# One loop over all middle quads, with the deciding of the bins under a condition in its body

## The chip, the cores and the metric

The kernel runs on one NeuronCore of a Trainium2 chip. The metric is the device time of one execution in microseconds (us); the kernel before has a median of 3551.32 us over 3 runs (3550.63 to 3552.33). One more execution was recorded by the hardware profiler; its trace is what the rows below come from.

TensorE (PE) multiplies matrices, its weight loads are listed apart as PEld. VectorE (DVE), ScalarE (ACT) and GpSimd (POOL) compute on tiles, SyncE (SP) issues the transfers between the memory of the chip and the on-chip buffers. Each engine has its own instruction stream and its own sequencer, which reads the stream and hands work to the engine; the streams meet only at semaphores. Register arithmetic, branches and waits are done by the sequencer alone; the rows call it DVEq, ACTq and SPq.

## The reference, cut to what matters

```python
bin_size = 256 // NUM_BINS                       # 1
dominant = _histc_argmax(x)                      # per image and channel: the fullest of 256 bins
pixel_bins = jnp.floor(x / bin_size).astype(jnp.int32)
att = (pixel_bins != dominant[:, :, None, None]).astype(x.dtype)
a = jnp.einsum('bchw,oc->bohw', att, conv1_w) + conv1_b[None, :, None, None]
a = jax.nn.relu(_bn(a, bn1_gamma, bn1_beta, bn1_mean, bn1_var))
a = jnp.einsum('bchw,oc->bohw', a, conv2_w) + conv2_b[None, :, None, None]
a = jax.nn.sigmoid(_bn(a, bn2_gamma, bn2_beta, bn2_mean, bn2_var))
return x * a
```

`x` is 16 images of 64 channels of 256 by 256 pixels in float32. For every channel of every image a histogram of 256 bins is counted and its fullest bin taken. Then each pixel becomes 0 where it lies in that bin and 1 elsewhere, two small layers across the channels make one number between 0 and 1 out of the 64, and `x` is scaled by it.

## The kernel before, in words

The work is a pipeline of two halves. The first counts histograms: a step loads 4 channels of two groups (`x1`), ScalarE turns them into integers (`quanta`, line 299; `high`, line 308; `low`, line 332), VectorE splits these into a high and a low part (lines 441, 443, 454) and writes one-hot bytes (`onehot_h`, `onehot_l`, line 375: eight and four instructions a step), and TensorE multiplies them into `counts` (line 496). ScalarE copies the counts out (`raw`, line 289), TensorE sums the diagonal (`diag`) and, every second step, the totals of a duet of steps (line 520), and VectorE copies those to `sums` (line 413). The second half applies the result to the image before: load `x2`, compare with the bin on ScalarE and VectorE (`att`, lines 322 and 465), first layer (`pre`, line 535), relu (`hidden`, line 281), second layer (`logit`, line 550), sigmoid (`gate`, line 273), product (`x`, line 392), store.

An image takes 16 steps (`ITEMS`), four quads of four steps (`STEPS`, `QUADS`). One step of the loops holds the pieces of both halves, each at its own lag (`L_LOAD1` to `L_OUT`), so that in a middle step every engine does one piece of each kind. Between two images, when the last totals of an image are in `sums`, VectorE decides the bins: lines 418 to 435, a chain of six kinds of small instructions that ends in `edge`, which the `att` activations of ScalarE (line 322) wait for through `s_edge`. That decision stands in the second step of the second quad of an image.

The order on each engine is the order of the code; there is no scheduler. `quads` drives SyncE, ScalarE and VectorE: the function `body` writes the instructions of one quad, and a `Fori` makes a loop of the hardware out of what is written in it. Each of the three engines has its own copy of the loop and its own counter. For the middle images (2 to 15) there is an outer loop over images; its body holds quad 0, quad 1 with the decision, and an inner loop that runs twice, for quads 2 and 3 (lines 73 to 78). TensorE is driven by `pairs`, which has loops of its own over pairs of steps.

Written out, the outer loop of VectorE is 354 instructions long (the inner loop 115 of them), that of ScalarE 309 (inner 103), that of SyncE 210 (inner 74), register arithmetic, waits and branches counted.

Of the kernel before, what the change touches and what calls it, by code (L numbers as in the profile page):

```python
# [6 lines left out]
P = 128  # L7
# [4 lines left out]
QUADS = 4  # L12
ITEMS = STEPS * QUADS
# [14 lines left out]
DUETS = ITEMS // 2  # L28
R = DUETS * CH
SLOTS = 2  # L30
TROWS = SLOTS * SLOT
# [16 lines left out]
class Quad:  # L48


    def __init__(self, o, rep, image=None):
        self.o, self.rep, self.image = o, rep, image

    def count(self, step, lag):
        return self.o * STEPS + (step - lag)
# [8 lines left out]
def quads(eng, images, body):  # L64
    total = images * QUADS
    body(Quad(0, 0))
    body(Quad(1, 1))
    with eng.Fori(2, QUADS + 1) as q:
        body(Quad(q, 2))
    body(Quad(5, 5, 1))  # L70
    body(Quad(6, 6))
    body(Quad(7, 7))
    if images > 2:
        with eng.Fori(2, images) as n:
            body(Quad(n * QUADS, 2 * QUADS))
            body(Quad(n * QUADS + 1, 2 * QUADS + 1, n))
            with eng.Fori(2, QUADS) as q:
                body(Quad(n * QUADS + q, 2 * QUADS + 2))
    body(Quad(total, total))
    body(Quad(total + 1, total + 1, images))  # L80
    with eng.Fori(total + 2, total + QUADS + 1) as q:
        body(Quad(q, total + 2))
    body(Quad(total + QUADS + 1, total + QUADS + 1))
# [34 lines left out]
def build(nc, x, w1t, w2r, par, keys_in, sel_in, gather_in, out, bin_scale):  # L118
    fp32, bf16, fp16 = mybir.dt.float32, mybir.dt.bfloat16, mybir.dt.float16
    fp8, u16, i16, i32 = mybir.dt.float8e5, mybir.dt.uint16, mybir.dt.int16, mybir.dt.int32  # L120
    ALU, ACT, AX = mybir.AluOpType, mybir.ActivationFunctionType, mybir.AxisListType
    ds = bass.ds

    images = x.shape[0] // C
    n1 = images * ITEMS
    ctx = ExitStack()
    with ctx:
# [17 lines left out]
        sums = sb("sums", [P, R, NL * 4], fp32)  # L145
# [193 lines left out]
        def _(dve):  # L339
            V = nc.vector  # L340
# [29 lines left out]
            def by_part(t, a):  # L370
                return t[0:TROWS, :, :].rearrange("p r (n a) -> p a r n", a=2)[:, a]
# [5 lines left out]
            def body(oc):  # L377
                o = oc.o
                for j in range(STEPS):
                    hot, hist, late = oc.exists(j, L_ONEHOT, n1), oc.exists(j, L_HIST, n1), oc.exists(j, L_LATE, n1)  # L380
                    prep, conv, last = oc.exists(j, L_PREP, n1), oc.exists(j, L_CONV, n1), oc.exists(j, L_OUT, n1)
                    decide = oc.image is not None
                    if hot:
                        ih, bh = oc.count(j, L_ONEHOT), (j - L_ONEHOT) % 2
                    if prep:
                        ip, bp = oc.count(j, L_PREP), (j - L_PREP) % 2

                    def product(s, lag):
                        e, k = oc.count(j, lag), buf2(j, lag)
                        dve.wait_ge(s_gate, e * 2 + (s + 1))  # L390
                        cols = x2[k][:, SUB * s:SUB * (s + 1)]
                        V.tensor_tensor(cols, cols, gate[s][:, :], ALU.mult).then_inc(s_product, 1)  # L392

                    def high_words(first, end):
                        for w in range(first, end):
                            shifted(words(onehot_h[bh], NH)[:, w], high[bh][:, :], 6 - w, 0x4040)

                    def low_words(first, end):
                        for n in range(first, end):
                            ins = shifted(words(onehot_l[bh], NL)[:, n], low[bh][:, :], 4 - LOWS[n], 0x5050)  # L400
                        return ins

                    if hot:
                        dve.wait_ge(s_high, ih + 1)
                        if oc.at_least(j, L_ONEHOT, 2):
                            dve.wait_ge(s_hist, ih * 2 - 2)
                        high_words(0, 4)
                    if j % 2 == 1 and oc.exists(j, L_TOTALS, n1):
                        d = o * 2 + (j - L_TOTALS) // 2
                        dve.wait_ge(s_totals, d + 1)  # L410
                        if oc.at_least(j, L_TOTALS, 2):
                            dve.wait_ge(s_sums, d)
                        V.tensor_copy(sums[0:TROWS, ds(((d + DUETS) % DUETS) * CH, CH), :],
                                      totals[0:TROWS, 0:64].rearrange("p (r k) -> p r k", r=CH)).then_inc(s_sums, 1)
                    if decide and j == 1:
                        dve.wait_ge(s_sums, oc.image * DUETS)
                        for a, unit in ((0, 64.0), (1, 256.0 * 1024.0)):
                            V.scalar_tensor_tensor(
                                out=by_part(sums, a), in0=by_part(sums, a), scalar=unit, in1=by_part(keys, a),
                                op0=ALU.mult, op1=ALU.add).then_inc(s_key, 1)  # L420
                        dve.wait_ge(s_key, oc.image * 2)
                        V.tensor_reduce(best[0:TROWS, :], sums[0:TROWS, :, :], axis=AX.X, op=ALU.max).then_inc(s_best, 1)
                        dve.wait_ge(s_best, oc.image)
                        V.transpose(turned[:, :], best[:, :]).then_inc(s_turned, 1)
                        dve.wait_ge(s_turned, oc.image)
                        V.tensor_reduce(kmax[:, :], turned[:, :].rearrange("r (s m) -> r s m", s=SLOTS),
                                        axis=AX.X, op=ALU.max).then_inc(s_kmax, 1)
                        dve.wait_ge(s_kmax, oc.image)
                        V.tensor_scalar(kbin[:, :], kmax[:, :], 255, 255, ALU.bitwise_and, ALU.bitwise_xor)\
                            .then_inc(s_kbin, 1)  # L430
                        dve.wait_ge(s_kbin, oc.image)
                        if oc.rep > QUADS + 1:
                            dve.wait_ge(s_halves, oc.image * ITEMS - ITEMS)
                        for q in range(P // R):
                            V.tensor_scalar(edge[R * q:R * (q + 1), :], kbin[:, q % 2:q % 2 + 1], -2.0, -0.5,  # L435
                                            ALU.mult, ALU.add).then_inc(s_edge, 1)
                    if prep:
                        dve.wait_ge(s_quanta, ip + 1)
                        if oc.at_least(j, L_PREP, 2):
                            dve.wait_ge(s_onehots, ip - 1)  # L440
                        V.tensor_scalar(low[bp][:, :], quanta[:, :].bitcast(u16), 0x780, 0x800,  # L441
                                        ALU.bitwise_and, ALU.bitwise_or).then_inc(s_lowbits, 1)
                        V.tensor_scalar(quanta[:, :].bitcast(u16), quanta[:, :].bitcast(u16), 11, None,  # L443
                                        ALU.logical_shift_right).then_inc(s_field, 1)
                    if hot:
                        high_words(4, 6)
                    if last:
                        product(1, L_OUT)
                    if hot:
                        high_words(6, NH)  # L450
                    if prep:
                        dve.wait_ge(s_mask, ip + 1)
                        dve.wait_ge(s_field, ip + 1)
                        V.tensor_tensor(high[bp][:, :], high[bp][:, :], quanta[:, :].bitcast(u16),  # L454
                                        ALU.logical_shift_left).then_inc(s_high, 1)
                    if conv:
                        product(0, L_CONV)
                    if hot:
                        dve.wait_ge(s_low, ih + 1)
                        low_words(0, 2)  # L460

                    if oc.exists(j, L_HALVES, n1):
                        e, a = oc.count(j, L_HALVES), att[(j - L_HALVES) % 2]
                        dve.wait_ge(s_halves, e + 1)
                        V.tensor_scalar(a[:, :], a[:, :].bitcast(u16), 1.0, None, ALU.is_gt).then_inc(s_att, 1)  # L465
                    if hot:
                        low_words(2, NL).then_inc(s_onehots, 1)
                    if late:
                        i, b = oc.count(j, L_LATE), (j - L_LATE) % 2
                        dve.wait_ge(s_big, i + 1)  # L470
                        V.scalar_tensor_tensor(out=parts[b][:, :, SMALL], in0=diag[:, 0:DCOLS], scalar=-8192.0,
                                               in1=parts[b][:, :, BIG], op0=ALU.add, op1=ALU.subtract)\
                            .then_inc(s_small, 1)
# [148 lines left out]
```

## Time and profile before

| | |
|---|---|
| median of 3 runs | 3551.32 us (3550.63 to 3552.33) |
| the profiled execution | 3549.78 us |
| its span, first to last instruction | 3548.0 us |
| granted TensorE clock, mean | 0.969 |
| busy: PE / DVE / ACT | 3109.2 / 3318.9 / 3311.1 us |
| bytes moved | 807.5 MB |

The span ends some 2 us short of the profiled execution's own time. In the rows, a line such as L375 is line 375 of the kernel, "issue" as a releaser means that the engine waited for nothing that the profile shows, and a number in brackets is the idle time of the engine ahead of that instruction.

### The profile page before, as it was taken

What the parts mean: (1) busy time and instruction counts of PE and PEld (TensorE: products, weight loads), DVE (VectorE), ACT (ScalarE), POOL (GpSimd) and SP (SyncE); (2) the same over time, 40 slices, a digit from 0 to 9 for tenths busy, and PEclk for the clock granted to TensorE, in tenths of its full rate; (3) what the DMA queues carried; (4) which work ended last, traced back from release to release, by engine and by line L of the source; (5) the groups of instructions that cost most, each with busy time, mean ns of one, the idle gap of its engine ahead of it and who ended that gap; (6) DMA issues with size and microseconds to landing.
All of it is one profiled execution on the core that took longest, in us unless ns stands there. A gap on an engine that the chain in (4) does not pass through costs nothing.

```text
span 3548.0 us, 185871 instructions
## 1 busy us (share of the span) xinstructions
PE 3109.2 (88%) x80896; PEld 2415.5 (68%) x80896; DVE 3318.9 (94%) x5166; ACT 3311.1 (93%) x2818; POOL 0.9 (0%) x5
## 2 busy tenths in 40 slices
PE   6889899899989988998998989988999898989955
PEld 5867677777767677676776767766777676767711
DVE  8989999999999999999999999999999999999832
ACT  6779999999999999999999999999999999999966
POOL 0000000000000000000000000000000000000000
PEclk9999999999999999999999999999999999999976
DMA  3368888888888888888888888888888888888787
GB/s 126 107 185 237 241 243 229 240 242 228 248 235 236 240 238 243 229 246 240 232 242 236 245 229 238 233 239 243 224 245 242 237 231 237 246 228 243 207 216 180
DMA packets 259084, 807.52 MB, mean 228 GB/s; under 512 B 29280, under 2 KB 29408, under 8 KB 226144
## 3 DMA queue, kind: packets, MB, share of 16 engines
q1 hardware_dynamic: 258912, 805.92, 79.4%
q14 instruction: 148, 1.21, 0.1%
q8 instruction: 24, 0.39, 0.0%
HBM read 537.37 MB, written 268.44 MB: 227 GB/s over the span
## 4 chain that ended last, share of the span: by engine, by line
DVE 33%; issue 23%; PE 22%; ACT 20%; ACTq 1%; DVEq 1%; DMA 0%; SPq 0%
DVE onehot_h L375 11%; PE counts L496 10%; DVE onehot_l L375 8%; ACT gate L273 7%; PE pre L535 6%; PE logit L550 5%; ACT att L322 5%; ACT hidden L281 4%; DVE high L454 3%; DVE x L392 3%; DVE att L465 3%; ACT raw L289 2%; DVE low L441 2%; DVE quanta L443 2%; ACT high L308 1%
## 5 line engine op out<-in xcount | busy, mean ns | idle before, releaser
L496 PEld LDWEIGHTS counts<-onehot_l,onehot_h 128*128 128x128 fp8e5 x65536 | 1950.9, 98 | 216.4 <-issue 209.6
L496 PE MATMUL counts<-onehot_l,onehot_h 128*128 128x64 fp8e5 x65536 | 2011.9, 193 | 47.4 <-DVE onehot_l L375 34.9
L375 DVE TENSOR_SCALAR onehot_h<-high 128x2048 uint16<-128x2048 uint16 x2048 | 1292.6, 683 | 36.1 <-issue 30.0
L535 PE MATMUL pre<-att,w_part 64*64 64x512 bf16 x6144 | 468.6, 409 | 368.2 <-DVE att L465 367.3
L392 DVE TENSOR_TENSOR x<-x,gate 128x1024 f32<-128x1024 f32 x512 | 624.1, 1219 | 155.5 <-ACT gate L273 147.4
L281 ACT ACTIVATE hidden<-pre,norm 128x1024 f32<-128x1024 f32 x512 | 688.4, 1345 | 77.4 <-PE pre L535 76.2
L273 ACT ACTIVATE gate<-logit,norm 128x1024 f32<-128x1024 f32 x512 | 689.6, 1347 | 22.5 <-PE logit L550 22.2
L375 DVE TENSOR_SCALAR onehot_l<-low 128x2048 uint16<-128x2048 uint16 x1024 | 658.2, 686 | 0.0
L550 PE MATMUL logit<-hidden,w 64*64 64x512 f32 x4096 | 579.2, 634 | 3.7 <-ACT gate L273 1.4
L322 ACT ACTIVATE att<-x,edge 128x2048 int16<-128x2048 f32 x256 | 551.4, 2154 | 0.5 <-DVE edge L435 0.5
L332 ACT ACTIVATE low<-low 128x2048 uint16<-128x2048 bf16 x256 | 528.9, 2066 | 0.0
L299 ACT ACTIVATE quanta<-x 128x2048 int16<-128x2048 f32 x256 | 525.3, 2052 | 1.9 <-DVE high L454 1.8
L308 ACT ACTIVATE high<-x 128x2048 uint16<-128x2048 f32 x256 | 523.8, 2046 | 0.4 <-DVE onehot_l L375 0.4
L535 PEld LDWEIGHTS pre<-att,w_part 64*64 64x64 bf16 x6144 | 157.5, 110 | 492.7 <-issue 439.4
L289 ACT ACTIVATE raw<-counts 128x512 f32<-128x512 f32 x512 | 377.0, 736 | 118.0 <-PE counts L496 106.1
L454 DVE TENSOR_TENSOR high<-high,quanta 128x2048 uint16<-128x2048 uint16 x256 | 310.3, 1212 | 0.4 <-ACT high L308 0.4
L550 PEld LDWEIGHTS logit<-hidden,w 64*64 64x64 f32 x4096 | 170.3, 142 | 99.4 <-issue 33.5
L508 PEld LDWEIGHTS diag<-raw,sel 128*32 128x32 f32 x4096 | 99.4, 108 | 196.4 <-issue 110.1
L465 DVE TENSOR_SCALAR att<-att 128x2048 bf16<-128x2048 uint16 x256 | 175.8, 687 | 11.3 <-ACT att L322 11.3
L441 DVE TENSOR_SCALAR low<-quanta 128x2048 uint16<-128x2048 uint16 x256 | 174.0, 680 | 3.2 <-ACT quanta L299 2.7
L443 DVE TENSOR_SCALAR quanta<-quanta 128x2048 uint16<-128x2048 uint16 x256 | 174.2, 681 | 0.0
L508 PE MATMUL diag<-raw,sel 128*32 128x128 f32 x4096 | 170.5, 281 | 1.0 <-issue 1.0
(29 smaller groups left out, 359.9 us busy)
## 6 DMA issues: line engine op xcount, KB each, us to landing
x<-in_x SPq DMA_DIRECT2D x256, 1024.0 KB, 5.7
x<-in_x SPq DMA_DIRECT2D x512, 512.0 KB, 6.4
out_y<-x SPq DMA_DIRECT2D x1024, 256.0 KB, 4.2
keys<-in_keys SPq DMA_DIRECT2D x1, 256.0 KB, 2.7
sel<-in_sel SPq DMA_DIRECT2D x1, 128.0 KB, 2.5
w_rest<-in_w1t SPq DMA_DIRECT2D x1, 32.0 KB, 1.9
w<-in_w SPq DMA_DIRECT2D x1, 32.0 KB, 2.0
x<-in_gather SPq DMA_DIRECT2D x1, 32.0 KB, 3.6
```

The lines of the kernel that those rows point to most:

```text
L273: A.activation(gate[s][:, :], logit[:, :], ACT.Sigmoid, scale=norm[:, 5:6], bias=norm[:, 1:2]).then_inc(s_gate, 1)
L281: A.activation(hidden[s][:, :], pre[:, :], ACT.Relu, scale=norm[:, 4:5], bias=norm[:, 0:1]).then_inc(s_hidden, 1)
L289: A.activation(raw[b][:, HCOLS * h:HCOLS * (h + 1)], counts[h][:, :], ACT.Copy).then_inc(s_raw, 1)
L299: A.activation(quanta[:, :], src, ACT.Copy, scale=128.0 * bin_scale, bias=-0.5)\
L308: A.activation(high[b][:, :], src, ACT.Sign, scale=-1.0, bias=255.0 + 2.0 ** -16)\
L322: A.activation(att[(j - L_HALVES) % 2][:, :].bitcast(i16), x2[k][:, :], ACT.Identity, scale=2.0, bias=edge[:, 0:1]).then_inc(s_halves, 1)
L332: A.activation(low[b][:, :], low[b][:, :].bitcast(bf16), ACT.Copy, scale=2.0 ** 111)\
L375: return V.tensor_scalar(dst, src.rearrange("p (t u) -> p t u", u=U), abs(by), mask, op, ALU.bitwise_and)
L392: V.tensor_tensor(cols, cols, gate[s][:, :], ALU.mult).then_inc(s_product, 1)
L496: last = T.matmul(counts[h][:, WN * g:WN * (g + 1)], oh[:, WM * at:WM * (at + 1)], ol[:, WN * at:WN * (at + 1)], start=t % PACK == 0, stop ...
L535: last = T.matmul(pre[C * k:C * (k + 1), 512 * side:512 * (side + 1)], w_part[n][rows, :], att[b][rows, SUB * s + 512 * k:SUB * s + 512 * ...
L550: last = T.matmul(logit[C * side:C * (side + 1), 512 * k:512 * (k + 1)], w2[rows, :], hidden[s][rows, 512 * side:512 * (side + 1)], start= ...
```

## The change

SyncE, ScalarE and VectorE run all 56 quads of the middle images in one loop with one body. The counter is the quad's number `q`. The image whose bins are decided is `(q - 1) // QUADS`, the image before it `(q - QUADS - 1) // QUADS`, and the decision runs where `q % QUADS == 1`. On VectorE it stands under a condition of the hardware; on ScalarE the wait for `s_edge` is now made in every quad, where it had been in one of four. Nothing is changed in TensorE's stream, in the arithmetic on tiles or in the transfers.

```diff
--- before.py
+++ after.py
@@ -48,8 +48,10 @@
-    def __init__(self, o, rep, image=None):
-        self.o, self.rep, self.image = o, rep, image
+    def __init__(self, o, rep, image=None, before=None, within=None):
+        self.o, self.rep, self.image, self.within = o, rep, image, within
+        self.before = image - 1 if before is None and image is not None else before
@@ -71,11 +73,8 @@
     if images > 2:
-        with eng.Fori(2, images) as n:
-            body(Quad(n * QUADS, 2 * QUADS))
-            body(Quad(n * QUADS + 1, 2 * QUADS + 1, n))
-            with eng.Fori(2, QUADS) as q:
-                body(Quad(n * QUADS + q, 2 * QUADS + 2))
+        with eng.Fori(2 * QUADS, total) as q:
+            body(Quad(q, 2 * QUADS, (q - 1) // QUADS, (q - QUADS - 1) // QUADS, q % QUADS == 1))
@@ -391,28 +390,7 @@
-                    if decide and j == 1:
+                    def decision():
                         dve.wait_ge(s_sums, oc.image * DUETS)
...
                         dve.wait_ge(s_kbin, oc.image)
                         if oc.rep > QUADS + 1:
-                            dve.wait_ge(s_halves, oc.image * ITEMS - ITEMS)
+                            dve.wait_ge(s_halves, oc.before * ITEMS)
...
+                    if decide and j == 1:
+                        if oc.within is None:
+                            decision()
+                        else:
+                            with dve.If(oc.within):
+                                decision()
```

VectorE, the end of the loops over the middle images, before. L77 is the inner loop's end, L74 the outer's:

```order
L375 TENSOR_SCALAR onehot_l<-low 128x256x8 x2
L471 SCALAR_TENSOR_TENSOR parts<-diag,parts 128x128
L77 REGISTER_ALU
L77 COMPARE_AND_BRANCH
L74 REGISTER_ALU
L74 COMPARE_AND_BRANCH
```

And now, where L76 is the only loop:

```order
L374 TENSOR_SCALAR onehot_l<-low 128x256x8 x2
L477 SCALAR_TENSOR_TENSOR parts<-diag,parts 128x128
L76 REGISTER_ALU
L76 COMPARE_AND_BRANCH
L374 TENSOR_SCALAR onehot_h<-high 128x256x8 x4
```

The branch from the end of an image back to its first quad (L74) is gone. It went back over 354 instructions; the one that is left goes back over 131.

VectorE, the decision in the second step of a quad, before (in the second quad's own copy of the body):

```order
L412 REGISTER_ALU
L413 COPY sums<-totals 32x64
L416 REGISTER_ALU
L418 SCALAR_TENSOR_TENSOR sums<-sums,keys 32x256 x2
L421 REGISTER_ALU
L422 TENSOR_REDUCE best<-sums 32x32
L424 STREAM_TRANSPOSE turned<-best 32x32
L426 TENSOR_REDUCE kmax<-turned 32x2
L429 TENSOR_SCALAR kbin<-kmax 32x2
L433 ISA
L435 TENSOR_SCALAR edge<-kbin 32x1 x4
L441 TENSOR_SCALAR low<-quanta 128x2048
```

And now, in the only body:

```order
L441 COMPARE_AND_BRANCH
L394 ISA
L396 SCALAR_TENSOR_TENSOR sums<-sums,keys 32x256 x2
L399 REGISTER_ALU
L400 TENSOR_REDUCE best<-sums 32x32
L402 STREAM_TRANSPOSE turned<-best 32x32
L404 TENSOR_REDUCE kmax<-turned 32x2
L407 TENSOR_SCALAR kbin<-kmax 32x2
L411 ISA
L413 TENSOR_SCALAR edge<-kbin 32x1 x4
L441 UNCONDITIONAL_BRANCH
L447 TENSOR_SCALAR low<-quanta 128x2048
```

The small instructions stand as they stood. Ahead of them are a register operation and a compare-and-branch that every quad passes, and behind them a branch to what follows; the two ISA rows are register arithmetic, now with divisions in it.

ScalarE, ahead of the `att` activation of the second step, before (in a quad of the inner loop):

```order
L281 ACTIVATE hidden<-pre,norm 128x1024
L273 ACTIVATE gate<-logit,norm 128x1024
L317 ISA
L321 ISA
L322 ACTIVATE att<-x_0,edge 128x2048
```

And now:

```order
L280 ACTIVATE hidden<-pre,norm 128x1024
L272 ACTIVATE gate<-logit,norm 128x1024
L316 ISA
L318 ISA
L320 ISA
L321 ACTIVATE att<-x_0,edge 128x2048
```

One piece of register arithmetic with a wait on `s_edge` has come in.

## Rows read from the trace of the kernel before

**Rows 1.** Line 471 of VectorE, once a step; count, ns min/median/max, first and last start.

```profile
L471 DVE SCALAR_TENSOR_TENSOR parts<-diag,parts x7: 299/300/304, 879.2 to 956.1; 128x128 f16<-128x128 f32 x7
```

**Rows 2.** Line 332 of ScalarE, once a step, the same stretch.

```profile
L332 ACT ACTIVATE low<-low x7: 1961/2104/2247, 876.9 to 953.5; 128x2048 uint16<-128x2048 bf16 x7
```

**Rows 3.** Windows: one image, and a stretch 11 us behind its outer back branch.

```profile
core 0: us, PE busy (x) PEld busy (x) DVE busy (x) ACT busy (x) POOL busy (x), PEclk, DMA share, GB/s
768.15:979.88 211.73, 191.46 (x5058) 149.73 (x5056) 207.01 (x323) 205.90 (x177) 0.00 (x0) 0.98 0.83 238
783.60:787.00 3.40, 3.19 (x22) 1.03 (x23) 3.40 (x7) 3.08 (x3) 0.00 (x0) 0.50 0.97 251
```

**Rows 4.** Line 74, the outer loop: its first sequencer instruction on VectorE, whole run.

```profile
L74 DVEq FUSED_REGOPS  x14: 74/74/87, 345.5 to 3105.9; - x14
```

**Rows 5.** Line 74 at one outer back branch, window 764 to 773.

```profile
L74 ACTq COMPARE_BRANCH  x1: 50/50/50, 764.8 to 764.8; - x1
L74 DVEq COMPARE_BRANCH  x1: 63/63/63, 768.1 to 768.1; - x1
L74 SPq COMPARE_BRANCH  x1: 50/50/50, 768.4 to 768.4; - x1
L74 SPq FUSED_REGOPS  x1: 65/65/65, 768.7 to 768.7; - x1
L74 ACTq FUSED_REGOPS  x1: 78/78/78, 770.3 to 770.3; - x1
L74 DVEq FUSED_REGOPS  x1: 74/74/74, 772.0 to 772.0; - x1
```

**Rows 6.** Timeline of VectorE across that branch: start us, us, engine, line.

```profile
769.95 0.29 DVE L471 SCALAR_TENSOR_TENSOR parts<-diag,parts 128x128 f16<-128x128 f32 x1
772.24 2.50 DVE L375 TENSOR_SCALAR onehot_h<-high 128x2048 uint16<-128x2048 uint16 x4 [1.99 <-issue]
...
794.37 1.23 DVE L392 TENSOR_TENSOR x<-x,gate 128x1024 f32<-128x1024 f32 x1 [0.78 <-ACT gate L273]
```

**Rows 7.** Line 375 of VectorE: what its engine sat idle for ahead of it.

```profile
  issue: 30.0, 13
```

**Rows 8.** Timeline of ScalarE behind the same branch.

```profile
770.38 0.60 ACT L289 ACTIVATE raw<-counts 128x512 f32<-128x512 f32 x1 [0.76 <-issue]
```

**Rows 9.** Line 77, an inner back branch, window 712 to 718.

```profile
L77 ACTq COMPARE_BRANCH  x1: 45/45/45, 713.4 to 713.4; - x1
L77 ACTq FUSED_REGOPS  x1: 74/74/74, 713.7 to 713.7; - x1
L77 DVEq COMPARE_BRANCH  x1: 63/63/63, 716.7 to 716.7; - x1
L77 DVEq FUSED_REGOPS  x1: 70/70/70, 717.0 to 717.0; - x1
```

**Rows 10.** Timeline of VectorE across that inner branch.

```profile
718.69 0.30 DVE L471 SCALAR_TENSOR_TENSOR parts<-diag,parts 128x128 f16<-128x128 f32 x1
718.89 2.49 DVE L375 TENSOR_SCALAR onehot_h<-high 128x2048 uint16<-128x2048 uint16 x4
```

**Rows 11.** Line 413 of VectorE in an inner quad, window 680 to 684.

```profile
L413 DVEq FUSED_REGOPS  x1: 136/136/136, 681.5 to 681.5; - x1
L413 DVE COPY sums<-totals x1: 205/205/205, 682.8 to 682.8; 32x64 f32 x1
```

**Rows 12.** Timeline of VectorE at a decision and behind it.

```profile
839.57 0.20 DVE L413 COPY sums<-totals 32x64 f32<-32x64 f32 x1
...
842.74 0.69 DVE L441 TENSOR_SCALAR low<-quanta 128x2048 uint16<-128x2048 uint16 x1
...
862.20 1.22 DVE L392 TENSOR_TENSOR x<-x,gate 128x1024 f32<-128x1024 f32 x1 [0.86 <-ACT gate L273]
```

**Rows 13.** Transfers of the page: instructions fetched by the queue that serves the three engines.

```profile
q14 instruction: 148, 1.21, 0.1%
```

More of the change, by code:

```diff
@@ L392, in product @@
                         V.tensor_tensor(cols, cols, gate[s][:, :], ALU.mult).then_inc(s_product, 1)
+                    def decision():
+                        dve.wait_ge(s_sums, oc.image * DUETS)
+                        for a, unit in ((0, 64.0), (1, 256.0 * 1024.0)):
+                            V.scalar_tensor_tensor(
+                                out=by_part(sums, a), in0=by_part(sums, a), scalar=unit, in1=by_part(keys, a),
+                                op0=ALU.mult, op1=ALU.add).then_inc(s_key, 1)
+                        dve.wait_ge(s_key, oc.image * 2)
+                        V.tensor_reduce(best[0:TROWS, :], sums[0:TROWS, :, :], axis=AX.X, op=ALU.max).then_inc(s_best, 1)
+                        dve.wait_ge(s_best, oc.image)
+                        V.transpose(turned[:, :], best[:, :]).then_inc(s_turned, 1)
+                        dve.wait_ge(s_turned, oc.image)
+                        V.tensor_reduce(kmax[:, :], turned[:, :].rearrange("r (s m) -> r s m", s=SLOTS),
+                                        axis=AX.X, op=ALU.max).then_inc(s_kmax, 1)
+                        dve.wait_ge(s_kmax, oc.image)
+                        V.tensor_scalar(kbin[:, :], kmax[:, :], 255, 255, ALU.bitwise_and, ALU.bitwise_xor)\
+                            .then_inc(s_kbin, 1)
+                        dve.wait_ge(s_kbin, oc.image)
+                        if oc.rep > QUADS + 1:
+                            dve.wait_ge(s_halves, oc.before * ITEMS)
+                        for q in range(P // R):
+                            V.tensor_scalar(edge[R * q:R * (q + 1), :], kbin[:, q % 2:q % 2 + 1], -2.0, -0.5,
+                                            ALU.mult, ALU.add).then_inc(s_edge, 1)
                     def high_words(first, end):
@@ L415, in body @@
                     if decide and j == 1:
[L416 to L432, printed above, removed]
-                            dve.wait_ge(s_halves, oc.image * ITEMS - ITEMS)
-                        for q in range(P // R):
-                            V.tensor_scalar(edge[R * q:R * (q + 1), :], kbin[:, q % 2:q % 2 + 1], -2.0, -0.5,
-                                            ALU.mult, ALU.add).then_inc(s_edge, 1)
+                        if oc.within is None:
[3 more added lines that the diff above has]
+                                decision()
                     if prep:
```

## The prediction

> **What bounds the kernel now.** I read the views in this order: the share of busy time, the pitch of one step on the two engines that are nearly always busy, the windows of one image, and then every idle stretch inside it. In the table of before, VectorE and ScalarE are both busy for over 3300 of 3548 us. In undisturbed steps line 471 of VectorE comes every (956.1 - 879.2) / 6 = 12.82 us [rows 1], and line 332 of ScalarE every (953.5 - 876.9) / 6 = 12.77 us [rows 2]. So both engines run at the same pace, and neither has anything to give: what either loses, the other loses soon after. Sixteen such steps would be 16 x 12.82 = 205.1 us. An image takes 211.7 us in the window [rows 3], and (3105.9 - 345.5) / 13 = 212.3 us on the average over 13 of them [rows 4]. The 6.6 to 7.2 us between are what there is to win or to lose.
>
> Where do they go? First, the decision. It has a copy that starts at 839.57 where the next large instruction starts at 842.74 [rows 12]; the copy and the wait for it would take some 0.14 us by themselves, so the decision costs 3.0 us, and 0.86 us of waiting for ScalarE's `gate` follows at 862.20 [rows 12]. The steady steps have such a wait of about 0.09 us in every second step, so 0.8 us of it is an extra. Second, the end of the outer loop. The branch of line 74 stands on VectorE's sequencer at 768.1, and the first instruction at its target runs at 772.0 [rows 5]: 3.8 us in which the sequencer reads nothing. The engine still had work until 769.95 + 0.29, and then stood still for 1.99 us with nothing to wait for, "issue" [rows 6]. On ScalarE the same branch stands at 764.8 and its target at 770.3, 5.4 us, of which 0.76 us come through to the engine [rows 5, 8]. SyncE's branch takes only 0.3 us [rows 5]. The sum of the image is then 205.1 + 3.0 + 0.8 + 2.0 and about 0.8 to 1.0 that follows the branch, 211.7 to 211.9, which is the window.
>
> **What the change removes.** The branch of line 74 goes. It is taken 13 times in the run (14 images, and the last falls through). The idle time ahead of line 375 with "issue" as its releaser is 30.0 us in 13 times [rows 7], 2.3 us for one. Behind each comes 0.78 us of waiting for `gate` at 794.37 [rows 6], where VectorE meets a ScalarE that was held up itself. TensorE has a part in it: from 783.60 to 787.00 its granted clock is 0.50 [rows 3], the lower of the two levels (1.2 against 2.4 GHz), some 11 us after VectorE stood still and stopped feeding it. With it and smaller delays I count 0.9 us for one branch, 13 x 0.9 = 12 us. Both together are 30 + 12 = 42 us. There is a second way to count it. An image without the branch would be 205.1 + 3.0 + 0.8 = 208.9 us, and 13 x (212.3 - 208.9) = 44 us. The two agree; I take 42.
>
> What is late next, once this is gone, is the decision, as before: VectorE's chain of 3.0 us and the wait behind it. They stay.
>
> **What it puts in their place.** The loop's own branch is now taken 55 times instead of 14 + 13, over 131 instructions on VectorE, 104 on ScalarE, 74 on SyncE. The nearest row is the inner loop of before, which goes back over 115 and 103: VectorE's branch at 716.7 has its target at 717.0, ScalarE's at 713.4 at 713.7 [rows 9], and VectorE's engine has no idle time there, 718.69 + 0.30 against 718.89 (the ends overlap) [rows 10]. That is 0.3 us hidden by 2 us of work that is handed over already. So 28 further branches of this kind cost nothing. If the cover were gone, they would cost 28 x 0.3 = 8 us.
>
> The condition is two more sequencer instructions in each of 56 quads. It stands behind line 413, where the sequencer is least ahead: its register arithmetic runs at 681.5 + 0.14, the copy itself at 682.8 [rows 11], so 1.2 us of cover. A compare-and-branch of 0.063 us and what it takes to go on at the target, together 0.3 us [rows 9], and a modulo, at most the 0.14 us of the row that has one [rows 11], are under 0.5 us. The 42 quads without a decision pay nothing; without cover it would be 42 x 0.45 = 19 us. In the 14 with a decision the sequencer waits for the bins, and so the engine has no more than the four small `edge` instructions queued, some 0.7 us, when the branch behind them is read: 0.3 us against 0.7, hidden as well. What is not hidden is the division ahead of `edge`, at the price of such arithmetic less than 0.1 us: 14 x 0.05 = 0.7 us. A gain from any of these instructions is excluded, as they are all additions.
>
> The Trainium skill puts a price on these ("Advanced Engine Details and Errata", Control Flow Timing): some 51 ns for a branch and 108 ns for a compare-and-branch. The 0.063 us of the row for the second is smaller, and by the page's figures 56 x 0.108 + 14 x 0.051 = 6.8 us would be an estimate of the most that uncovered branches cost, against 0 in my sum.
>
> ScalarE has three pieces of register arithmetic ahead of `att` instead of two, about 0.05 us in each quad. Its instructions follow one another without a gap at 12.77 us a step [rows 2], so its sequencer is ahead too: nothing. SyncE's branches were short and stay so. The transfers are the same.
>
> **The sum.** The profiled execution took 3549.8 us, 1.8 us more than its span. 3549.8 - 42 + 0.7 = 3508.5. The median of the runs is 1.5 us above that execution: 3510 us, 1.2% faster.
>
> **The rivals.**
>
> *A. The new body is too long to be held (slower).* That the far branch stalls and the near one doesn't suggests that a sequencer holds only some stretch of its instructions and fetches the rest anew: the queue of fetches has 148 packets with 1.21 MB [rows 13], 8.2 KB each. VectorE's branch over 354 instructions stalls, ScalarE's over 309 too, SyncE's over 210 doesn't [rows 5], nor do 115 and 103 [rows 9]. VectorE's new body of 131 is longer than any loop of its own that ran without a stall, and its condition jumps forward as well. The point from which this decides lies between 115 and 354 for VectorE. If it is under 131, each of 55 branches costs what one of the 13 did, 42 / 13 = 3.2 us: 55 x 3.2 = 178 us come, 42 go, 3510 + 178 = 3688 us. Against it: SyncE's 210 without a stall. I give it 0.07.
>
> The Trainium skill has that rule ("Runtime: NRT & Kernel Launch", Instruction fetch mechanics): a taken branch whose target isn't in the window of two pages waits for a fetch of it. By the sizes on that page (16 KiB for 256 instructions) the window would be 512 instructions, in which branches over 354 and 309 would mostly have been hits; the rows show both as misses, so the window is shorter here. By the same sizes a packet of 8.2 KB would be 128 instructions, and 131 just over one, which would speak for this rival.
>
> *B. The covers are thinner than I think (smaller gain).* The condition costs 8 to 19 us, or the 12 us that follow the branch come back behind other instructions, as two engines at 12.77 and 12.82 us a step have little to catch up with. For it: the 1.2 us of cover are one row. Against it: the inner branch shows nothing on the engine. The time is 3510 + 8 to 3510 + 19, or 3522: 3518 to 3530. 0.11.
>
> *C. The period is held by something else (no change).* Were ScalarE or the transfers the ones that need 211.7 us for an image, VectorE would only wait elsewhere. ScalarE needs 16 x 12.77 = 204.3 and stands still for part of the decision; the engines of the transfers are busy for 0.83 [rows 3]. It would be 3549. 0.04.
>
> *D. More comes back (larger gain).* If ScalarE, no longer held up for 5.4 us once an image, is ahead when the decision comes, the 0.8 us behind it go as well: 14 x 0.8 = 11 us, 3499 us. 0.08.
>
> **How the numbers follow.** My forecast has 0.70. 3510 us is its time, its own range 3503 to 3518. The range of 8 in 10 is 3497 to 3526, with D and most of B. Less than 0.2% (7 us) is about what a measurement of this kernel can't tell from no change. Faster by more: the forecast, B and D, 0.70 + 0.11 + 0.08 = 0.89, less 0.01 for a B that eats all. Within: C and that, 0.05. Slower: A, 0.07.
>
> **What would show it.** VectorE's line of one-hot writes (375 before) has no more idle time with "issue" as releaser in the middle images. The new loop's branch has its target 0.3 us behind it, on all three engines, 55 times. An image is 208.9 us long, one stretch of half clock in it instead of two. The fetches fall well under 148. I am wrong if the idle time stands behind every quad (A), if VectorE is idle ahead of the instructions behind the condition (B), if the image remains at 211.7 us with longer waits for `gate` (C).

## The result and the profile after

The changed kernel takes 3512.93 us in the median of 5 runs (3510.12 to 3513.23), against 3551.32 us before (5 runs, 3550.63 to 3552.33): a ratio of 0.9892, 95% interval 0.9878 to 0.9905. That is 38.4 us less, 1.1%; 3510 us had been forecast. The profiled execution took 3510.12 us. Ratio and interval of an experiment below are taken in the same way, against runs of the kernel before made beside it.

The page of the kernel after, the span and then the busy time of each engine:

```profile
span 3508.3 us, 186305 instructions
PE 3090.4 (88%) x80896; PEld 2413.3 (69%) x80896; DVE 3316.9 (95%) x5166; ACT 3304.9 (94%) x2818; POOL 0.9 (0%) x5
```

The span is 39.7 us shorter. VectorE is busy 3316.9 us where it was busy 3318.9 us: its work is the same, and the idle time between is what went. The loop's branch on the three engines in one place (window 600 to 616; columns as in [rows 5], duration in ns, then the start in us):

```profile
L76 ACTq COMPARE_BRANCH  x1: 45/45/45, 604.3 to 604.3; - x1
L76 ACTq FUSED_REGOPS  x1: 68/68/68, 604.6 to 604.6; - x1
L76 DVEq COMPARE_BRANCH  x1: 56/56/56, 607.6 to 607.6; - x1
L76 DVEq FUSED_REGOPS  x1: 63/63/63, 607.9 to 607.9; - x1
L76 SPq COMPARE_BRANCH  x1: 54/54/54, 608.0 to 608.0; - x1
L76 SPq FUSED_REGOPS  x1: 56/56/56, 608.3 to 608.3; - x1
```

And VectorE's timeline across it, and the first wait behind the decision that follows:

```profile
609.61 0.30 DVE L477 SCALAR_TENSOR_TENSOR parts<-diag,parts 128x128 f16<-128x128 f32 x1
609.81 2.49 DVE L374 TENSOR_SCALAR onehot_h<-high 128x2048 uint16<-128x2048 uint16 x4
...
647.68 1.22 DVE L391 TENSOR_TENSOR x<-x,gate 128x1024 f32<-128x1024 f32 x1 [0.83 <-ACT gate L272]
```

Where [rows 5] had 3.8 us between branch and target on VectorE and 5.4 us on ScalarE, each has 0.3 us, as SyncE has, and VectorE goes on without a gap where [rows 6] had 1.99 us. The list of what VectorE's one-hot writes wait for has no "issue" any more ([rows 7] had 30.0 us in 13 times):

```profile
  PE counts L502: 6.5, 5
```

The queue of instruction fetches, on the page ([rows 13] had 148 packets):

```profile
q14 instruction: 14, 0.11, 0.0%
```

Windows of four images in a row (stretch, us, then busy time and count of PE, PEld, DVE, ACT and POOL, granted TensorE clock, DMA share, GB/s):

```profile
847.10:1056.00 208.90, 190.03 (x5064) 149.48 (x5060) 206.89 (x324) 205.47 (x176) 0.00 (x0) 0.99 0.84 241
1056.00:1264.60 208.60, 189.68 (x5061) 149.22 (x5057) 206.80 (x323) 205.47 (x176) 0.00 (x0) 0.99 0.84 241
1264.60:1474.60 210.00, 191.10 (x5068) 150.78 (x5064) 206.89 (x324) 205.48 (x176) 0.00 (x0) 0.99 0.83 240
1474.60:1683.40 208.80, 189.88 (x5056) 149.56 (x5052) 206.84 (x323) 205.47 (x176) 0.00 (x0) 0.99 0.84 241
```

These images take 208.6 to 208.9 us, and one takes 210.0 us, against 211.7 us in [rows 3]. Over the whole loop it goes on so: every fourth image takes 210.0 us, the first one 210.3 us. What was left open is why a far branch stalls and a near one doesn't, how much of it is which engine's, and how near the new body is to the edge.

### The profile page after: what moved, and what is told of

It is laid out like the page before. It is cut to its first block, busy times and chain, and to the rows that moved or that the text cites. A ratio compares the mean times of both kernels' runs of the same rounds, so it can differ in the third digit from the quotient of the medians.

```text
span 3508.3 us, 186305 instructions
## 1 busy us (share of the span) xinstructions
PE 3090.4 (88%) x80896; PEld 2413.3 (69%) x80896; DVE 3316.9 (95%) x5166; ACT 3304.9 (94%) x2818; POOL 0.9 (0%) x5
## 4 chain that ended last, share of the span: by engine, by line
ACT 32%; issue 24%; DVE 23%; PE 19%; ACTq 1%; DVEq 0%; DMA 0%; SPq 0%
PE counts L502 9%; ACT att L321 9%; ACT gate L272 8%; DVE onehot_h L374 7%; ACT hidden L280 7%; DVE onehot_l L374 6%; PE logit L556 5%; PE pre L541 5%; ACT raw L288 4%; ACT high L307 3%; DVE high L460 2%; DVE att L471 2%; DVE x L391 2%; DVE low L447 1%; DVE quanta L449 1%
## 5 line engine op out<-in xcount | busy, mean ns | idle before, releaser
L280 ACT ACTIVATE hidden<-pre,norm 128x1024 f32<-128x1024 f32 x512 | 758.1, 1481 | 73.1 <-PE pre L541 72.1
L272 ACT ACTIVATE gate<-logit,norm 128x1024 f32<-128x1024 f32 x512 | 759.0, 1482 | 19.4 <-PE logit L556 17.9
L541 PE MATMUL pre<-att,w_part 64*64 64x512 bf16 x6144 | 460.3, 403 | 348.1 <-DVE att L471 347.2
L321 ACT ACTIVATE att<-x,edge 128x2048 int16<-128x2048 f32 x256 | 585.0, 2285 | 0.5 <-DVE edge L413 0.5
L556 PE MATMUL logit<-hidden,w 64*64 64x512 f32 x4096 | 568.3, 623 | 3.6 <-ACT gate L272 1.4
L298 ACT ACTIVATE quanta<-x 128x2048 int16<-128x2048 f32 x256 | 564.6, 2206 | 1.8 <-DVE high L460 1.8
L331 ACT ACTIVATE low<-low 128x2048 uint16<-128x2048 bf16 x256 | 562.5, 2197 | 0.0
L307 ACT ACTIVATE high<-x 128x2048 uint16<-128x2048 f32 x256 | 559.9, 2187 | 0.4 <-DVE onehot_l L374 0.4
L288 ACT ACTIVATE raw<-counts 128x512 f32<-128x512 f32 x512 | 452.0, 883 | 91.6 <-PE counts L502 91.6
```

The costliest lines, as they stand in the source:

```text
L272: A.activation(gate[s][:, :], logit[:, :], ACT.Sigmoid, scale=norm[:, 5:6], bias=norm[:, 1:2]).then_inc(s_gate, 1)
L280: A.activation(hidden[s][:, :], pre[:, :], ACT.Relu, scale=norm[:, 4:5], bias=norm[:, 0:1]).then_inc(s_hidden, 1)
L288: A.activation(raw[b][:, HCOLS * h:HCOLS * (h + 1)], counts[h][:, :], ACT.Copy).then_inc(s_raw, 1)
L298: A.activation(quanta[:, :], src, ACT.Copy, scale=128.0 * bin_scale, bias=-0.5)\
L307: A.activation(high[b][:, :], src, ACT.Sign, scale=-1.0, bias=255.0 + 2.0 ** -16)\
L321: A.activation(att[(j - L_HALVES) % 2][:, :].bitcast(i16), x2[k][:, :], ACT.Identity, scale=2.0, bias=edge[:, 0:1]).then_inc(s_halves, 1)
```

## The experiments

### One engine at a time

VectorE alone, and ScalarE alone, got the one loop. The edit, here for VectorE alone:

```diff
-def quads(eng, images, body):
+def quads(eng, images, body, one=True):
...
+        if one:
             with eng.Fori(2 * QUADS, total) as q:
                 body(Quad(q, 2 * QUADS, (q - 1) // QUADS, (q - QUADS - 1) // QUADS, q % QUADS == 1))
+        else:
+            with eng.Fori(2, images) as n:
+                body(Quad(n * QUADS, 2 * QUADS))
+                body(Quad(n * QUADS + 1, 2 * QUADS + 1, n))
+                with eng.Fori(2, QUADS) as q:
+                    body(Quad(n * QUADS + q, 2 * QUADS + 2))
...
-            quads(sp, images, body)
+            quads(sp, images, body, one=False)
...
-            quads(act, images, body)
+            quads(act, images, body, one=False)
```

VectorE alone. Expected: 

> VectorE has the one loop, ScalarE and SyncE keep the outer and the inner loop of before. Theory T (the far back branch stalls the sequencer of each engine for itself, and most of the loss is VectorE's own 2.3 us idle time): the 30 us with issue as releaser ahead of the one-hot writes go; ScalarE still stops for 5.4 us on its sequencer, and some 1 us of that reaches VectorE as waiting for gate, 13 times. About 3525 us. Rival O (the two stalls overlap and either alone costs the whole 3.2 us): no gain, 3551 us. Rival V (ScalarE's stall is covered altogether): 3513 us.

Measured: 3529.56 us (4 runs), ratio 0.9942, interval 0.9925 to 0.9958: 21.5 us of the 38 us. VectorE's "issue" ahead of the one-hot writes is gone. ScalarE's stall is as before, and here is what it does to VectorE. ScalarE's timeline behind one of its far branches, with idle time and releaser in brackets:

```profile
768.70 0.60 ACT L295 ACTIVATE raw<-counts 128x512 f32<-128x512 f32 x1 [0.90 <-issue]
```

VectorE's timeline in the same stretch:

```profile
771.13 0.69 DVE L454 TENSOR_SCALAR low<-quanta 128x2048 uint16<-128x2048 uint16 x1 [0.31 <-ACT quanta L305]
777.79 1.23 DVE L398 TENSOR_TENSOR x<-x,gate 128x1024 f32<-128x1024 f32 x1 [0.69 <-ACT gate L279]
...
791.66 1.22 DVE L398 TENSOR_TENSOR x<-x,gate 128x1024 f32<-128x1024 f32 x1 [0.54 <-ACT gate L279]
```

ScalarE's 0.90 us come back as 0.31 + 0.69 + 0.54 us on VectorE, 1.5 us behind this branch, of which some 0.1 to 0.2 us is the small wait that undisturbed steps have too. By the run's time it is 17 us (3529.6 - 3512.9) in 13 branches, 1.3 us each. Theory T had the mechanism, with 1 us instead of 1.3. That either stall alone costs everything (rival O) falls for ScalarE's, and so does rival V.

ScalarE alone. Expected: 

> ScalarE has the one loop, VectorE and SyncE keep the loops of before. Theory T: VectorE's idle time of 2.3 us at each of 13 outer back branches stays (30 us), only what ScalarE added behind it goes, about 0.8 us in 13 times. About 3540 us. Rival O (either stall alone costs all): 3551 us. Rival A2 (ScalarE's stall was the cause and VectorE's was covered by it): 3513 us.

Measured: 3551.68 us (10 runs), ratio 1.0004, interval 0.9994 to 1.0014: no gain at all. Theory T's 3540 us fell, and rival O has this half. What VectorE's one-hot writes wait for:

```profile
  issue: 27.3, 13
```

VectorE's timeline at one of the 13 far branches:

```profile
774.96 2.50 DVE L381 TENSOR_SCALAR onehot_h<-high 128x2048 uint16<-128x2048 uint16 x4 [1.89 <-issue]
797.13 1.23 DVE L398 TENSOR_TENSOR x<-x,gate 128x1024 f32<-128x1024 f32 x1 [0.85 <-ACT gate L279]
```

The wait for `gate` that follows VectorE's stall is 0.85 us although ScalarE's far branch is gone: it doesn't need a stall of ScalarE's own. In this trace ScalarE waits in between for `pre`, `logit` and `counts` of TensorE (0.40, 0.44 and 1.42 us). The last of these comes just behind a stretch of TensorE at half clock, some 12 us after VectorE stood still (the columns are those of [rows 3]):

```profile
786.80:790.20 3.40, 3.40 (x33) 1.39 (x26) 3.31 (x8) 2.56 (x3) 0.00 (x0) 0.50 0.97 258
```

That VectorE's stall left TensorE without work, and so set this off, is read from the order of the rows; no run switched it off. So the two stalls lie over one another. VectorE's alone costs the whole 38 us, ScalarE's alone costs 17 us, and both together no more than the first.

### What makes the branch stall: its length?

The loop with two quads in a body, half as many branches over a body almost twice as long:

```diff
-        with eng.Fori(2 * QUADS, total) as q:
-            body(Quad(q, 2 * QUADS, (q - 1) // QUADS, (q - QUADS - 1) // QUADS, q % QUADS == 1))
+        with eng.Fori(QUADS, total // 2) as h:
+            body(Quad(h * 2, 2 * QUADS))
+            q = h * 2 + 1
+            body(Quad(q, 2 * QUADS + 1, (q - 1) // QUADS, (q - QUADS - 1) // QUADS, h % 2 == 0))
```

Expected: 

> The one loop with two quads in its body on the three engines, the condition in the second: bodies of 244 (VectorE), 204 (ScalarE) and 141 (SyncE) instructions, 27 back branches taken instead of 55, half of the conditions. Theory T with a window of more than 244 instructions: no stall, 3513 us as with one quad. Rival W (the window is shorter than 244 for VectorE): each of 27 branches costs what one cost before, 27 x 3.2 = 86 us more, about 3600 us, with 27 idle times of 2 to 3 us with issue as releaser ahead of the one-hot writes. ScalarE, with 204, would stand between.

Measured: 3509.62 us (4 runs), ratio 0.9882, interval 0.9866 to 0.9899. No stall; a branch back over 244 instructions is free. The interval overlaps that of the changed kernel (0.9878 to 0.9905), so this isn't shown to be a faster version.

All four quads written out, one loop over the images, no condition:

```diff
-        with eng.Fori(2 * QUADS, total) as q:
-            body(Quad(q, 2 * QUADS, (q - 1) // QUADS, (q - QUADS - 1) // QUADS, q % QUADS == 1))
+        with eng.Fori(2, images) as n:
+            body(Quad(n * QUADS, 2 * QUADS))
+            body(Quad(n * QUADS + 1, 2 * QUADS + 1, n))
+            body(Quad(n * QUADS + 2, 2 * QUADS + 2))
+            body(Quad(n * QUADS + 3, 2 * QUADS + 3))
```

Expected: 

> One loop over the images, four quads written out, no condition and no inner loop: bodies of 459 (VectorE), 404 (ScalarE) and 262 (SyncE) instructions, 13 back branches taken. Theory T (it is the distance of the back branch that costs, not the inner loop's exit in front of it): the 13 stalls are back at 2 to 3 us each on VectorE, 3551 us as before, perhaps with a stall on SyncE too that its lead hides. Rival N (the nesting of two loops, two branches in a row, is what stalls): 3512 us. Rival P (a window of some 512 instructions that the nested loops missed by their place only): no stall, 3512 us.

Measured: 3552.95 us (10 runs), ratio 1.0005, interval 0.9996 to 1.0015: as before. All three engines now stall at the far branch (window 760 to 780):

```profile
L76 ACTq COMPARE_BRANCH  x1: 45/45/45, 768.0 to 768.0; - x1
L76 DVEq COMPARE_BRANCH  x1: 63/63/63, 771.3 to 771.3; - x1
L76 SPq COMPARE_BRANCH  x1: 54/54/54, 771.7 to 771.7; - x1
L76 ACTq FUSED_REGOPS  x1: 78/78/78, 773.7 to 773.7; - x1
L76 DVEq FUSED_REGOPS  x1: 74/74/74, 775.7 to 775.7; - x1
L76 SPq FUSED_REGOPS  x1: 64/64/64, 776.3 to 776.3; - x1
```

VectorE reads nothing for 4.4 us, ScalarE for 5.7 us, and SyncE for 4.6 us where [rows 5] had 0.3. The time is that of the kernel before, in which SyncE didn't stall, so its stall costs nothing that can be seen. SyncE waits for the other engines and for its own stores in 2212 us of the run. So neither the nesting nor two branches in a row is needed for a stall. The gain of the change is not that one of two nested loops is gone, but that the far branch is.

### Length or place?

The times at which instructions are fetched, set beside the place in the stream where each engine stood, come at the same places in each image. The trace of ScalarE alone shows it best, since there VectorE's branch is the only one that stalls. One image of it, from one far branch to the next (window 770 to 983), has five fetches:

```profile
q14 instruction: 5, 0.04, 0.1%
```

They start at 772.8, 779.1, 815.1, 874.1 and 933.0 us. The first two come with the stall, and the later ones are 59 us apart, in which VectorE works off some 130 of the 468 instructions that it records in an image. That suggested that a stream is fetched and held in fixed pieces of some 128 instructions. An "end" is below the last instruction of such a piece, and a branch "reaches over" an end that lies between its target and itself. Two quads a body were kept, and harmless instructions put in: increments of a semaphore that nobody waits for, between the one-hot writes of VectorE (`INSIDE`) or once ahead of the loop (`AHEAD`).

```diff
+            spare = sem("spare")
+            left = [0]
+            def pad():
+                if left[0] > 0:
+                    left[0] -= 1
+                    dve.sem_inc(spare, 1)
+            def ahead():
+                for i in range(AHEAD):
+                    dve.sem_inc(spare, 1)
...
                             shifted(words(onehot_h[bh], NH)[:, w], high[bh][:, :], 6 - w, 0x4040)
+                            pad()
...
+    if ahead is not None:
+        ahead()
     if images > 2:
```

A body of 320, where `INSIDE` is 76. Expected: 

> The loop of two quads a body, with 76 increments of a semaphore that nobody waits for spread between VectorE's one-hot writes, so that its body is 320 instructions long (instructions 489 to 808 of its stream) against 244. Theory L (a stream is held in fixed pieces, and a back branch stalls when its target lies three pieces back; from the times of the fetches a piece is some 128 instructions and they end near 443, 571, 699 and 827): no stall, 3510 us. Rival C (what is held is a number of instructions back, between 244 and 309, for ScalarE's 309 stalled): each of 27 back branches stalls VectorE, 27 x 3.0 = 81 us more, about 3590 us.

Measured: 3512.31 us (2 runs), ratio 0.9895, interval 0.9875 to 0.9915, no stall. ScalarE's 309 instructions of the kernel before stalled and VectorE's 320 here don't: rival C's number of instructions is out, unless the two engines differ.

A body of 280, not moved, where `INSIDE` is 36. Expected: 

> The same body of 280 instructions, not moved (489 to 768): over two ends of pieces. Theory L: no stall, 3510 us. Rival C: the same time as the moved one.

Measured: 3508.42 us (2 runs), ratio 0.9884, interval 0.9864 to 0.9904, no stall. The page has 16 fetches in the whole run.

The same body of 280, moved by 71 instructions. Expected: 

> The same with 36 increments in the body (280 instructions) and 71 ahead of the loop, which move it to instructions 560 to 839 of VectorE's stream. Theory L: the body now reaches over three ends of pieces (571, 699, 827), so its back branch stalls 27 times: about 3590 us, with 27 idle times with issue as releaser ahead of the one-hot writes. Rival C: as the next run, whichever way that goes.

Measured: 3673.01 us (2 runs), ratio 1.0348, interval 1.0326 to 1.037: the same instructions 71 places further on take 165 us more. The page has 152 fetches, (152 - 16) / 27 = 5 for each turn of the loop. Its waits with "issue" as releaser on VectorE (total, times, longest):

```profile
DVE onehot_h L379 <- issue: 89.2, 27, 3.7
DVE x L410 <- issue: 9.3, 10, 1.4
```

One of its 27 branches, on the sequencer and then on the engine:

```profile
L79 DVEq COMPARE_BRANCH  x1: 56/56/56, 570.7 to 570.7; - x1
L79 DVEq FUSED_REGOPS  x1: 74/74/74, 576.4 to 576.4; - x1
```

```profile
576.62 2.50 DVE L379 TENSOR_SCALAR onehot_h<-high 128x2048 uint16<-128x2048 uint16 x4 [3.65 <-issue]
582.62 1.23 DVE L410 TENSOR_TENSOR x<-x,gate 128x1024 f32<-128x1024 f32 x1 [1.09 <-issue]
```

The direction is theory L's, the size isn't: 165 / 27 = 6.1 us a branch instead of 3.0. The stall is 5.7 us long instead of the 3.8 of [rows 5], and at this branch a second wait of 1.09 us comes a few instructions on; there are ten such in the run. The two rows above are 98.5 of the 165 us. Most of the rest is waiting that follows: VectorE waits 183.5 us for `gate` in all, against 137.6 us in the run that isn't moved, and TensorE's mean granted clock is 0.952 against 0.974. Rival C, for which place is nothing, is out. Here the target stands some ten instructions ahead of an end of a piece, so that two pieces may be wanted at once. ScalarE's stalls fit that: its target is instruction 301, with an end near 315, and they are 5.4 us long in [rows 5] and 5.7 us with four quads. That this is why the stall is longer was not tested by itself.

The last one turns it round: the kernel before, with both its loops, only moved.

```diff
-def quads(eng, images, body):
+def quads(eng, images, body, ahead=0, spare=None):
...
+    for _ in range(ahead):
+        eng.sem_inc(spare, 1)
     if images > 2:
         with eng.Fori(2, images) as n:
...
-            quads(act, images, body)
+            quads(act, images, body, 50, sem("spare_act"))
...
-            quads(dve, images, body)
+            quads(dve, images, body, 97, sem("spare_dve"))
```

Expected: 

> The kernel before, loops and all (VectorE's outer body 354 instructions, ScalarE's 309), with increments of a semaphore that nobody waits for ahead of the outer loop: 97 on VectorE, 50 on ScalarE. They move VectorE's body from instructions 489-842 to 586-939 of its stream, and ScalarE's from 301-609 to 351-659. Theory L (what is held are fixed pieces of some 128 instructions; a back branch over two ends of pieces is free, over three it stalls; the ends are near 571, 699, 827, 955 on VectorE and near 315, 443, 571, 699 on ScalarE): both bodies now reach over two ends only and neither stalls, so the whole gain of the change comes without it: 3513 us, idle time with issue as releaser gone, the queue of fetches at some 16 packets. The increments themselves cost 97 x 0.07 = 7 us of VectorE's sequencer once, of which 4 us may show. Rival D (distance alone, 309 and 354 are too far, 320 was free for another reason): 3551 us.

Measured: 3520.54 us (4 runs), ratio 0.9908, interval 0.9892 to 0.9925. The queue of fetches on its page, and what is left of "issue" on VectorE:

```profile
q14 instruction: 19, 0.16, 0.0%
DVE onehot_h L377 <- issue: 7.4, 1, 7.4
```

The 13 stalls are gone, with a branch back over 354 instructions in every image. One wait of 7.4 us is left, where the 97 increments are read; without it, 3520.5 - 7.4 = 3513.1 us, the time is that of the changed kernel. From the first middle image to the last the loop's target is read at 358.3 and at 3073.0 us, 208.8 us an image, against 212.3 in [rows 4]. Theory L held, and distance alone is out.

The fetches of this run show what is held. Behind the loop's start there are six between 380 and 480 us, in the first image, and none from there to 3290 us:

```profile
q14 instruction: 6, 0.05, 0.2%
```

Six would be two for each of the three engines. VectorE's body (instructions 586 to 939) lies in three pieces. By its pace it enters the second of them at about 409 us and the third at about 466 us, and there are fetches at 409.8 and 467.2 or 473.3 us. Entering a piece thus goes with a fetch of the next one, here also of one that lies wholly behind the loop, and still none of the loop's own pieces is fetched again. So the runs fit four pieces, about 512 instructions: the one being read, the next one, and the two behind, which are what a back branch can reach. The five fetches for each stall fit as well, four pieces of the body and one ahead. Which fetch is whose is worked out from times; the trace doesn't name the engine.

### The price of the condition

Six more conditions with nothing in them, ahead of the decision in the body of the changed kernel:

```diff
                         else:
+                            for _ in range(6):
+                                with dve.If(oc.within):
+                                    pass
                             with dve.If(oc.within):
                                 decision()
```

Expected: 

> The changed kernel with six more empty conditions ahead of the decision in VectorE's body, all on the same register. Each is a compare-and-branch over one branch, taken in 42 of 56 quads. Theory T (the sequencer is 1.2 us ahead there; a condition costs it 0.06 + 0.16 us): 6 x 0.22 = 1.3 us are just the cover, so up to 0.5 us of idle time in 42 quads: 3513 to 3535 us, with the idle time ahead of line 447 or the copy of line 435. In the other 14 quads they cost 6 x 0.1. Rival H (the sequencer is ahead by more, as the engine's queue fills again at once): 3513 us. Rival F (a taken forward branch makes the sequencer fetch anew): 42 x 6 x 3 us, over 4000 us.

Measured: 3508.85 us (4 runs), ratio 0.9889, interval 0.9872 to 0.9905: no cost. VectorE's wait ahead of the instruction behind them (total, times, longest):

```profile
DVE low L450 <- issue: 7.6, 42, 0.2
```

Theory T's idle time is there, 0.18 us in each of the 42 quads without a decision, so the cover is used up at about seven conditions. Yet it isn't in the run's time: one of the steps that follow is shorter by as much (12.63 us instead of 12.82). VectorE's small waits for `gate`, 0.09 us in every second step and so 0.18 us in a quad, come less often (39 instead of 69 in twelve images): they are at least part of that slack. A single condition is far from showing.

## Why the prediction was right, and where not

**The far branch.** 13 branches with 30 us of idle time on VectorE, gone: right, and line 374 has no "issue" left. Moving the loop alone takes the same idle time away, so it is the far branch's and nothing else's.

**What follows each branch.** The amount, some 0.9 us, was right, and its cause was wrong. The prediction put it down to "a ScalarE that was held up itself", with TensorE having a part. With ScalarE's stall taken away and VectorE's kept, the wait behind it is 0.85 us, and the run gains nothing. It follows from VectorE's own stall, as far as the trace shows by way of TensorE. ScalarE's stall is hidden under VectorE's as long as that is there, and is worth 17 us once it isn't. Had only ScalarE been changed, this step would have forecast a gain that doesn't exist; my expectation for that run did. The total came out right in spite of this step, since the change took both stalls away.

**The sum.** 42 - 0.7 = 41.3 us had been forecast for the profiled execution; it was 39.7 us. Term by term: VectorE's 13 periods of [rows 4], 212.3 us each, became (3065.5 - 346.4) / 13 = 209.2 us, 41.2 us in all. The loop starts 0.9 us later (346.4 against 345.5), and the other 0.6 us come behind the loop. The median of the runs was put 1.5 us above the profiled execution and is 2.8 us above it, 3512.9 us instead of 3510. The image "without the branch" was put at 208.9 us; three of four have it. The fourth has 210.0 us, which was not foreseen.

**The clock.** One stretch of half clock (granted clock 0.50) an image instead of two was right. TensorE's granted clock over the span rose from 0.969 to 0.975. Behind the decision the stretch stays, and the 0.83 us of waiting for `gate` with it. So rival D, in which that wait goes too, is out. In the image of 210.0 us the stretch lasts 6.8 us instead of 3.4 us, and there the wait is 1.98 us.

**The condition and the near branches.** Nothing, as forecast: VectorE has no idle time with "issue" as releaser behind the condition, as rival B wanted it. The one cost in the sum, 0.05 us for the division in each decision, was near. From the copy to the next large instruction it is now 3.21 us, where [rows 12] had 3.17:

```profile
833.86 0.20 DVE L435 COPY sums<-totals 32x64 f32 x1
837.07 0.69 DVE L447 TENSOR_SCALAR low<-quanta 128x2048 uint16<-128x2048 uint16 x1
```

The cover of 1.2 us read from one pair of rows was sound: seven conditions use it up. That VectorE would still lose nothing then, since the steps that follow make up the 0.18 us in each quad, was not in the prediction, which had called both engines without anything to give.

**Rival A, the body that is too long.** It didn't come, and its rule was the wrong one. It looked for a number of instructions between 115 and 354, and gave SyncE's 210 as the evidence against. No such number is behind it: 354 and 280 are each free in one place and stall in another. By the rule of pieces a body of 131 can't reach over three ends, wherever it stands, and so it was never near the edge. That this rival was given little was right; the reason given for it was not. The Trainium skill ("Runtime: NRT & Kernel Launch", Instruction fetch mechanics) has the mechanism, a taken branch whose target isn't held makes the sequencer fetch before it goes on, and the runs agree with it: 3.8 to 5.7 us a time. The prediction read the misses at 354 and 309 instructions as a window shorter than the 512 instructions that follow from that section's sizes. That doesn't follow. Four pieces of 128 are 512 too, but the one fetched ahead is among them, and a branch back can use two ends of the rest. What differs from the section is the piece: its blocks have 256 instructions, and the runs fit pieces of 128, with packets of 8.2 KB.

## What to carry to other kernels

Idle time with "issue" as its releaser at the same line in each turn of a loop was here the mark of a back branch that stalls; the sequencer's own rows around the branch (branch, and first instruction at its target) show how long, and the count of instruction fetches whether anything is fetched again. By the rule that fits these runs, a loop body of up to about two pieces of 128 instructions is safe wherever it stands, and none of that length (103 to 244 on VectorE and ScalarE) stalled; a longer one may be free or cost several us a turn by its place, and code put in ahead of it can turn the one into the other. Before a stall of one engine is given a price, look whether another engine stalls over it: the two here were worth together what the larger one was worth alone, and taking away only the smaller one brought nothing.

## What the runs showed of the hardware that I had not expected

That the place of a loop in its stream decides: 3508.4 us and 3673.0 us for the same body of 280 instructions, 71 instructions apart; 3553.4 us and 3520.5 us for the kernel before and the same kernel moved, measured side by side. All the runs of VectorE and ScalarE fit pieces of some 128 instructions, of which a branch may reach over two ends and not over three. On VectorE the ends are near instructions 571, 699 and 827 of its stream. That is from the times of the fetches. The stalls by themselves put the first only between 560 and 583, as the moved body of 280, instructions 560 to 839, has to hold three ends. A body that just touches an end wasn't tried.

For SyncE it stays open. Its body that is free has 210 instructions and 293 records in the trace, as a transfer leaves two records, and the one that stalls has 262 and 374. Which of the counts matters, and where its ends are, isn't known.

It stays open why every fourth image has twice the half clock and some 1.2 us more.
